# The setup block's programs moved to the head of the first expert layer, and x loaded in four transfers

## The diff under test

The setup block (`setup_phase`) and its call are gone. What each engine did in it now stands at the head of that engine's list in the first layer's block, without a common end. x comes in four transfers, batches 0, 1, 2 to 3 and 4 to 7, instead of three (0, 1 to 3, 4 to 7); the third stands between the gate weights and the up weights. The statistics of batches 4 and 5 move from ahead of the rounds into round 0, those of 6 and 7 from round 0 to round 1, and GpSimd scales 4 to 5 and 6 to 7 in two groups. ScalarE takes the upper half of the gate weights behind the columns of batch 0 and the rows of batch 1, and that of the up weights behind the rows of batch 2. VectorE takes the lower half of the up weights behind the first choice. The bias transpose writes into free columns of the bank `ps_table`. GpSimd makes `ident` and `before` ahead of the index patterns.

```diff
@@ first_ffn_phase
-    GROUPS = ((0, 1), (1, 2), (2, 4), (4, 8))
+    GROUPS = ((0, 1), (1, 2), (2, 4), (4, 6), (6, 8))
...
+        bias_cols = ps_table[:, E:E + 25]
...
@@ sync, ahead of the stores of rows
+                sp.dma_start(W["x"][:, 0, :, :], x_view[:, 0, :, :]).then_inc(W["x_first_in"], DMA)
+                sp.wait_ge(filled, 1)
+                sp.dma_start(raw_router[:, :, 0:E], a["L0_ffn_Wr"].rearrange("(p c) e -> p c e", c=C)).then_inc(router_in, DMA)
+                sp.dma_start(W["x"][:, 1, :, :], x_view[:, 1, :, :]).then_inc(W["x_second_in"], DMA)
+                half = HS // 2
+                for s in range(2):
+                    sp.dma_start(W["raw_gate"][:, :, s * half:(s + 1) * half],
+                                 a["L0_ffn_Sg"][s].rearrange("(p c) h -> p c h", c=C)).then_inc(W["gate_in"], DMA)
+                sp.dma_start(W["x"][:, 2:4, :, :], x_view[:, 2:4, :, :]).then_inc(W["x_in"], DMA)
+                for s in range(2):
+                    sp.dma_start(W["raw_up"][:, :, s * half:(s + 1) * half],
+                                 a["L0_ffn_Su"][s].rearrange("(p c) h -> p c h", c=C)).then_inc(W["up_in"], DMA)
+                sp.dma_start(W["shared_down"][:, :, :],
+                             a["L0_ffn_Sd"].rearrange("s (q p) d -> p (s q) d", p=P)).then_inc(W["down_in"], DMA)
+                sp.dma_start(W["x"][:, 4:NB, :, :], x_view[:, 4:NB, :, :]).then_inc(W["x_rest_in"], DMA)
@@ gpsimd
...
                 for b in range(NB):
                     add_masks(b)
-                    if b == 0:
-                        scale(*GROUPS[3])
+                    if b < 2:
+                        scale(*GROUPS[3 + b])
                     mark_ranks(b)
@@ tensor
+                pe.wait_ge(made, 1)
+                pe.wait_ge(b_in, 4 * DMA)
+                pe.transpose(bias_cols, bias_rows[:, :], W["ident"][0:25, 0:25]).then_inc(bias_psum, 1)
                 transposes(0)
@@ scalar
...
+                act.wait_ge(router_in, DMA)
+                act.activation(W["router"][0][:, :, :], raw_router[:, :, :], ACT.Copy).then_inc(router_hi, 1)
+                act.wait_ge(W["x_first_in"], DMA)
                 normalise(0)
+                columns_hi(0)
+                act.wait_ge(W["x_second_in"], DMA)
+                normalise(1)
                 weights_upper(W["raw_gate"], W["gate_in"], W["gate"])
-                columns_hi(0)
-                act.wait_ge(W["x_in"], DMA)
-                normalise(1)
                 read_logits_t(0)
-                weights_upper(W["raw_up"], W["up_in"], W["up"])
                 columns_hi(1)
                 read_logits(0)
+                act.wait_ge(W["x_in"], DMA)
                 normalise(2)
+                weights_upper(W["raw_up"], W["up_in"], W["up"])
@@ vector
+                dve.wait_ge(W["x_first_in"], DMA)
                 take_moments(0)
+                dve.wait_ge(router_hi, 1)
+                dve.tensor_tensor(W["router"][1][:, :, :], raw_router[:, :, :], W["router"][0][:, :, :].bitcast(F32), ALU.subtract)
+                dve.wait_ge(W["x_second_in"], DMA)
+                take_moments(1)
+                dve.wait_ge(bias_psum, 1)
+                dve.tensor_scalar(W["bias"][:, 0:H], bias_cols[:, 0:H], SCALE, None, ALU.mult)
+                dve.tensor_copy(W["bias"][:, H:25], bias_cols[:, H:25])
+                columns_lo(0)
                 dve.wait_ge(W["x_in"], DMA)
-                for b in range(1, 4):
-                    take_moments(b)
-                columns_lo(0)
+                take_moments(2)
+                take_moments(3)
                 weights_lower(0, W["raw_gate"], W["gate"])
-                dve.wait_ge(W["x_rest_in"], DMA)
-                take_moments(4)
-                take_moments(5)
-                weights_lower(1, W["raw_up"], W["up"])
                 columns_lo(1)
+                dve.wait_ge(made, 1)
                 for b in range(NB):
                     choose(b)
+                    if b == 0:
+                        weights_lower(1, W["raw_up"], W["up"])
                     if b + 2 < NB:
                         columns_lo(b + 2)
                     if b == 0:
-                        take_moments(6)
-                        take_moments(7)
+                        dve.wait_ge(W["x_rest_in"], DMA)
+                    if b < 2:
+                        take_moments(2 * b + 4)
+                        take_moments(2 * b + 5)
```

More of the change, by code:

```diff
@@ L90, in end @@
         return [self.kept.pop(n) for n in names]
[L93 to L175, removed]
@@ L914, in first_ffn_phase @@
         gather_dma = [m.sem(f"gather_dma{j}") for j in range(J)]
+        m_setup = Memory(nc, ctx, W["kept"], "setup")
+        raw_router = m_setup.sb("raw_router", [P, C, P])
+        bias_rows = m_setup.sb("bias_rows", [25, P])
+        bias_cols = ps_table[:, E:E + 25]
+        made, filled, router_in, b_in, bias_psum, router_hi, pool_done = m_setup.sems(
+            "made filled router_in b_in bias_psum router_hi pool_done")
+        x_view = a["L0_attn_x"].rearrange("b (j p) d -> p b j d", p=P)
         def bank_of(u):
@@ L1021, in gather_slots @@
                                                 bounds_check=NB * S - 1, oob_is_err=False).then_inc(slot_dma[q % SLOTBUFS], DMA)
+                pool.memset(W["ident"][:, :], 0.0).then_inc(pool_done, 1)
+                pool.memset(W["before"][:, :], 1.0).then_inc(pool_done, 1)
+                pool.memset(W["ones"][:, :], 1.0)
+                pool.memset(W["half"][:, :], -0.5)
+                pool.wait_ge(pool_done, 2)
+                pool.affine_select(out=W["ident"][:, :], in_=W["ident"][:, :], compare_op=ALU.not_equal, fill=1.0,
+                                   base=0, pattern=[[-1, P]], channel_multiplier=1)
+                pool.affine_select(out=W["before"][:, :], in_=W["before"][:, :], compare_op=ALU.is_gt, fill=0.0,
+                                   base=0, pattern=[[1, P]], channel_multiplier=-1)
+                pool.iota(W["rank_number"][:, :], pattern=[[1, CAP]], base=0, channel_multiplier=0,
+                          allow_small_or_imprecise_dtypes=True)
+                pool.iota(W["lane"][:, :], pattern=[[0, 1]], base=0, channel_multiplier=1,
+                          allow_small_or_imprecise_dtypes=True)
+                pool.iota(W["own_slot"][:, :, :], pattern=[[P, SLOTS // P]], base=TAG, channel_multiplier=1,
+                          allow_small_or_imprecise_dtypes=True)
+                pool.iota(W["row_of"][:, :, :, :], pattern=[[P * K, NB * J], [1, K]], base=-NOWHERE, channel_multiplier=K,
+                          allow_small_or_imprecise_dtypes=True)
+                pool.iota(W["first_slot_of"][:, :], pattern=[[CAP, E]], base=0, channel_multiplier=0,
+                          allow_small_or_imprecise_dtypes=True).then_inc(made, 1)
                 for first, last in GROUPS[:3]:
@@ L1298, in split_wo @@
                     act.activation(W["wo"][0][:, h, :], W["wo"][1][:, h, :].bitcast(F32), ACT.Copy).then_inc(wo_hi, 1)
+                act.wait_ge(filled, 1)
+                for first, last, name in ((0, 16, "L0_attn_bq"), (16, 20, "L0_attn_bk"), (20, 24, "L0_attn_bv")):
+                    act.dma_start(bias_rows[first:last, :], a[name].rearrange("(h p) -> h p", p=P)).then_inc(b_in, DMA)
+                act.dma_start(bias_rows[24:25, 0:E], a["L0_ffn_router_bias"].rearrange("(h p) -> h p", p=E)).then_inc(b_in, DMA)
+                act.dma_start(W["bo"][:, :], a["L0_attn_bo"].partition_broadcast(P)).then_inc(W["bo_in"], DMA)
+                act.wait_ge(router_in, DMA)
+                act.activation(W["router"][0][:, :, :], raw_router[:, :, :], ACT.Copy).then_inc(router_hi, 1)
+                act.wait_ge(W["x_first_in"], DMA)
                 normalise(0)
+                columns_hi(0)
+                act.wait_ge(W["x_second_in"], DMA)
+                normalise(1)
                 weights_upper(W["raw_gate"], W["gate_in"], W["gate"])
-                columns_hi(0)
-                act.wait_ge(W["x_in"], DMA)
-                normalise(1)
                 read_logits_t(0)
-                weights_upper(W["raw_up"], W["up_in"], W["up"])
                 columns_hi(1)
                 read_logits(0)
+                act.wait_ge(W["x_in"], DMA)
                 normalise(2)
+                weights_upper(W["raw_up"], W["up_in"], W["up"])
                 for b in range(NB):
@@ L1319, in _ @@
                         unit_tanh(b)
-                    if b == 0:
+                    if b == 1:
                         act.wait_ge(W["x_rest_in"], DMA)
@@ L1494, in y_columns_lo @@
                                       W["xt0"][0][:, :, :].bitcast(F32), ALU.subtract)
+                dve.memset(raw_router[:, :, :], 0.0)
+                dve.memset(bias_rows[:, :], 0.0).then_inc(filled, 1)
+                dve.memset(W["zeros"][:, :], 0.0)
+                dve.memset(W["mask_sum"][:, :], 0.0)
                 for n in range(2):
```

(18 more changed lines are left out.)

## The computation

```python
# x: (8, 256, 256) float32, 2048 rows of 256
x = x + 0.5 * ffn(layernorm(x), Wr, router_bias, Wg, Wu, Wd, Sg, Su, Sd)
x = x + attn(layernorm(x), Wq, bq, Wk, bk, Wv, bv, Wo, bo)   # 16 heads of 128, 4 groups
x = x + 0.5 * ffn(layernorm(x), ...the same weights...)

def ffn(x, ...):                       # N = 2048 rows, E = 64 experts, K = 4, H = 64, CAP = 64
    scores = softmax(x @ Wr + router_bias)
    top, idx = top_k(scores, K);  w = top / top.sum(-1)
    pos = rank of each (row, k) within its expert, in order of rows;  valid = pos < CAP
    xb[e, pos] = rows sent to expert e
    h = silu(xb @ Wg[e]) * (xb @ Wu[e]);  yb = h @ Wd[e]
    out = sum over k of yb[idx, pos] * w * valid
    hs = silu(x @ Sg[s]) * (x @ Su[s]);  return out + sum over s of hs @ Sd[s]
```

## The kernel as it stood

| | before |
|---|---|
| median of three runs | 837.32 us |
| the profiled execution | 840.84 us |
| its span | 839.1 us |
| TensorE matmul busy | 781.0 us (93%) |
| VectorE busy | 601.2 us (72%) |
| ScalarE busy | 520.2 us (62%) |
| GpSimd busy | 345.4 us (41%) |

### Its profile

How to read it: one execution, slowest core, us unless ns; L and a number is a source line. 1 busy time by engine, 2 the same in 40 slices (tenths; PEclk the granted TensorE clock), 3 DMA queues, 4 the chain that set the end, 5 groups by cost and what they waited for, 6 DMA issues and landing times. The chain is left out here.

```text
span 839.1 us, 19615 instructions
## 1 busy us (share of the span) xinstructions
PE 781.0 (93%) x6713; PEld 736.0 (88%) x6713; DVE 601.2 (72%) x1589; ACT 520.2 (62%) x1410; POOL 345.4 (41%) x479
## 2 busy tenths in 40 slices
PE   2997899977999999999999999999999989999895
PEld 1896778977999999999999999999999978988794
DVE  5675443566887888888888888888878864545478
ACT  3552454325877977977877877877877863245330
POOL 3677751427630364364364364454104004326500
PEclk9999999999999999999999999999999998999998
DMA  8670698535930011011000000100000009945392
GB/s 289 222 272 7 197 342 278 182 95 172 348 106 1 21 33 54 20 32 48 26 27 31 27 26 22 33 20 17 2 1 10 2 1 293 322 123 168 101 397 102
DMA packets 86195, 93.85 MB, mean 112 GB/s; under 512 B 6824, under 2 KB 78634, under 8 KB 85906
## 3 DMA queue, kind: packets, MB, share of 16 engines
q1 hardware_dynamic: 76688, 72.30, 26.4%
q0 software_dynamic: 9216, 20.17, 7.4%
q10 hardware_dynamic: 194, 0.14, 0.1%
HBM read 63.84 MB, written 38.34 MB: 122 GB/s over the span
## 5 line engine op out<-in xcount | busy, mean ns | idle before, releaser
L2103 ACT ACTIVATE attn_prob<-attn_ps_s,attn_neg_max 128x256 f32<-128x256 f32 x256 | 118.8, 472 | 24.5 <-DVE attn_neg_max L2204 24.0
L425 POOL DMA_INDIRECT slot_x<-all_route_xn,all_scatter_at x64 | 63.2, 988 | 114.6 <-DVE all_route_xn L416 96.9
L2124 ACT ACTIVATE attn_ot_hi<-attn_ps_o,all_bias 128x256 fp32r<-128x256 f32 x128 | 60.6, 474 | 64.3 <-PE attn_ps_o L62 63.5
L2209 DVE TENSOR_TENSOR attn_prob_t_lo<-attn_ps_pt,attn_prob_t_hi 128x512 fp32r<-128x512 f32 x128 | 87.3, 682 | 0.6 <-ACT attn_prob_t_hi L2111 0.5
L2204 DVE TENSOR_REDUCE attn_neg_max<-attn_ps_s 128x2 f32<-128x512 f32 x128 | 86.9, 679 | 0.0
L2230 DVE SCALAR_TENSOR_TENSOR attn_ot_lo<-attn_ps_o,all_bias,attn_ot_hi 128x256 fp32r<-128x256 f32 x128 | 61.3, 479 | 26.7 <-ACT attn_ot_hi L2124 25.7
L2000 PE MATMUL attn_ps_pt<-all_ident,attn_prob 128*128 128x128 f32 x512 | 77.2, 273 | 3.4 <-DVE attn_prob L2225 2.7
L2026 PE MATMUL attn_ps_y<-all_wo_hi,attn_ot_lo 128*128 128x256 f32 x256 | 75.7, 296 | 3.1 <-DVE attn_ot_lo L2230 3.0
L2111 ACT ACTIVATE attn_prob_t_hi<-attn_ps_pt 128x512 fp32r<-128x512 f32 x128 | 76.8, 600 | 0.4 <-PE attn_ps_pt L2000 0.4
L60 PE MATMUL attn_ps_s<-attn_keys_hi,attn_qt_lo 128*128 128x256 f32 x256 | 72.5, 283 | 0.0
L61 PE MATMUL attn_ps_o<-attn_prob_t_lo,attn_vals_hi 128*128 128x256 f32 x256 | 72.4, 283 | 0.0
(11 more groups left out here) (382 smaller groups left out, 2612.3 us busy)
## 6 DMA issues: line engine op xcount, KB each, us to landing
routed<-all_zeros SPq DMA_DIRECT2D x4, 2048.0 KB, 18.4
experts_weights<-routed SPq DMA_DIRECT2D x8, 1024.0 KB, 13.1
slot_x<-all_zeros SPq DMA_DIRECT2D x2, 2144.0 KB, 15.0
experts_slot_in<-slot_x SPq DMA_DIRECT2D x16, 268.0 KB, 2.8
ffn_weights<-in_L_ffn_Wg SPq DMA_DIRECT2D x16, 256.0 KB, 3.8
ffn_weights<-in_L_ffn_Wu SPq DMA_DIRECT2D x16, 256.0 KB, 4.4
ffn_weights<-in_L_ffn_Wd SPq DMA_DIRECT2D x16, 256.0 KB, 5.2
slot_y<-ffn_slot_out SPq DMA_DIRECT2D x16, 256.0 KB, 5.5
```

Source lines behind the costliest of these rows:

```text
L425: pool.indirect_dma_start(self.W["slot_x"], bass.IndirectOffsetOnAxis(ap=self.scatter_at[n][:, jk:jk + 1], axis=0), self.columns.xn[n][:, ...
L2103: op = act.activation(prob[c % 2][:, j, :], ps_s[c % 2][:, j, :], ACT.Exp, bias=neg_max[c % 2][:, j:j + 1], accum_out=row_sum[c % 2][:, j: ...
L2209: dve.tensor_tensor(prob_t[c % 2][1][:, :, :], ps_pt[c % 2][:, :, :], prob_t[c % 2][0][:, :, :].bitcast(F32), ALU.subtract).then_inc(pt_re ...
```

## Forecast, written ahead of the run

It took waits along the start's chain to bound the first 25 us or so, and TensorE behind that. 837.3 less 3.7 for the earlier first product plus 0.3 for added work gave 833.9 us, between 831.0 and 836.8.

## On the chip

About level: a run takes 0.31% less time than it did.

| | before | after |
|---|---|---|
| median of 22 runs each | 837.31 us (835.8 to 841.8) | 835.76 us (831.99 to 838.54) |
| ratio of the times | 1 | 0.9969, 95% interval 0.9956 to 0.9983 |
| the profiled execution | 840.84 us | 834.42 us |
| its span | 839.1 us | 832.7 us |
| TensorE matmul busy | 781.0 us | 781.5 us |

0.31% of 837.3 is 2.6 us, with an interval of 1.4 to 3.7 us. The two plain medians lie closer, 1.55 us apart, a ratio of 0.9981, which is inside the same interval. So the runs show a gain of one to four microseconds, and its size is better read from the traces. No engine has less to do, so all of it is time in which engines stood idle. The profiled pair differs by 6.4 us, which is more than the many runs show. The traces tell where the rest comes from, further down.

A forecast was written before the change was run, and what follows sets the result against it.

The forecast's parts named there:

- The allowance of 0.3 us: Added to the forecast time for one more GpSimd scaling group and 2 us of VectorE statistics in round 1.
- the start is a chain in which nothing is saturated: First 25 us or so: each engine waits for the chain from x's first batch to the router product, then split weights.
- TensorE is the bound behind it: From 30 to 60 us TensorE is full, so an earlier start should be kept to the end if the rounds feed it.
- the first statistics waited because the block waited for the bias transpose: Setup block: first batch lands at about 3.6 us, statistics start at 8.48, since VectorE first ends the block.
- the statistics could start near 3.7, the rows near 6.6 and the router product near 10.3 us: Head of the kernel: the router product moves from 15.05 to about 10.3 us, 4.7 us earlier.
- the first gate and up product would start at 18.5 us: TensorE's first gate and up product, at 22.24 us before, waits for both lower halves and comes 3.7 us earlier.
- the clock would rise as late after the start as before: TensorE's clock after the start: the rise keeps its delay, with no time taken off the gain.
- one more scaling group costs some 3 us on GpSimd: Extra GpSimd work of some 3 us; with VectorE's moved statistics it takes 0.3 us off the gain.
- The way to the other side: Round 1: extra scaling delays masks and ranks by 3 us or more, TensorE stops, 838.5 us; slower by over 0.5%: 0.07.

## Review

### Why the direction came out as forecast, and which terms were off

The measured ratio is 0.9969 (0.9956 to 0.9983), some 2.6 us of 837.3. The plain medians, 837.31 and 835.76 us, lie 1.55 us apart. The forecast was 833.9 us, 3.4 us faster.

The main cause: TensorE's first gate and up product, and with it all that follows in the routing rounds, starts earlier. It does so for two reasons. The first statistics no longer wait for a setup block's common end (8.48 to 3.55 us). And the statistics of batches 4 and 5 no longer stand ahead of up's lower half, where VectorE would now have to wait for the last transfer of x, which lands near 16 us. Both are needed for the full gain:

- With the statistics of batches 4 to 7 put back ahead of up's lower half, and scaled in one group, VectorE stood 2.30 us at that transfer. The product started at 21.56 us instead of 19.26, and the time was 837.85 us, ratio 1.0000 (0.9979 to 1.0020).
- With the block removed and the old order kept it was 837.27 us, ratio 0.9983 (0.9964 to 1.0003). Its trace was 1.2 us ahead in the routing rounds where the whole change was 2.2 ahead; the interval of the runs tells it neither from the whole change nor from no change.
- With the block kept and everything else changed it was 843.26 us, ratio 1.0066 (1.0044 to 1.0089). Of this loss the trace shows 2.15 us in the rounds; the rest is open.

In the traces the sum was 3.0 us gained at the product, 0.7 lost up to the first ranks and 0.1 in the rounds, so 2.2 us. The forecast had 3.7, nothing and 0.3. The allowance of 0.3 us was for something that hardly came, and that it made up for part of the other two is luck. Step by step:

- That the start is a chain in which nothing is saturated, and that TensorE is the bound behind it: right. TensorE was busy 9.86 us of 10 and 20.00 of 20 in the stretches from 30 to 60 us after the change, and its shift of 2.27 us at 28.81 us was still 2.24 us at 80.28.
- That the first statistics waited because the block waited for the bias transpose: right for the profiled execution, where VectorE copied the biases until 7.63 us and went on at 8.02. It is not all that the common end waits for. In a second execution of the same kernel the biases were copied at 6.64 us and VectorE still left the block only at 7.45, 0.53 us behind the end of SyncE's last issue of a transfer. With the block kept and everything else changed, the biases were copied at 5.87 us and VectorE left at 8.17, again 0.53 us behind SyncE. The timing points to SyncE's issues as the second cause, and no run isolates it. If it is, an earlier bias transpose alone would have ended the block near 7.4 us instead of 8.0, an estimate from the end of the issues at 6.83 us and these 0.53.
- That the statistics could start near 3.7, the rows near 6.6 and the router product near 10.3 us, the last since the copy of the gate weights no longer stands before the first columns: right, at 3.55, 6.78 and 10.46. In the kernel before this copy cost nothing, since ScalarE still stood 0.27 us for TensorE behind it. With the block removed and the old order kept, it held the columns back: it waited 2.06 us for the gate weights, and the router product came at 12.21 us.
- That the first gate and up product would start at 18.5 us by statistics 12.2, scaling 3.0, rows 1.1, upper half 1.0 and lower half 1.2: the links were right, each named by the trace's waits, and their sum was mis-sized by 0.8 us. It started at 19.26. The statistics of batches 2 and 3 ended at 12.69 instead of 12.2, since their transfer (512 KB, issued at 3.95, 6.7 us) held VectorE until 10.65. The links behind them took 6.57 us (12.69 to 19.26) instead of 6.3, with the hand-offs between engines that the sum left out. So 3.0 us were gained there, and not 3.7; in a second pair of executions it was 2.55 (21.68 to 19.13). With the upper half of up made ahead of the rows of batch 2, the product started at 17.96 us and the kernel took 833.28 us, ratio 0.9952 (0.9929 to 0.9975) to before. So it was these halves that held the product in the changed kernel.
- That the clock would rise as late after the start as before: this is the step that failed. The profile lists a granted clock of 1.00 for this stretch, but the matmuls of both kernels follow each other every 0.21 us at first (256 columns, the level of 1.2 GHz) and every 0.12 us later (2.4 GHz). The rise came 2.1 us after the first product before and 3.9 us after it in the changed kernel, near 24.4 and 23.2 us. So 15 of the unit's 24 matmuls started before the rise instead of 10, and from the product to the first ranks it took 5.06 us against 4.35. In a second execution of each it was 4.90 against 4.64, with 13 and 12 matmuls. The gain of 2.98 us at the product is thus 2.27 at the ranks (2.55 and 2.29 in the second pair). Over eight traces the rise came 1.4 to 4.4 us behind the product, in no order of the starts. The kernel with the earliest product of all, at 17.96 us, had 12 matmuls before it. So the start does not fix the rise, and whether the change itself delays it stays open. The Trainium skill (TensorE: Matmul & The Clock Gate, Part 1) says that how many matmuls run at the low level can differ from run to run for the same kernel; the second executions agree, with 13 instead of 15 after the change and 12 instead of 10 before it.
- That one more scaling group costs some 3 us on GpSimd, and that 0.3 us come off for it and the moved statistics: both were set too high. Two groups of two batches took 2.05 and 2.04 us (from 25.47 and 33.60) where one of four took 2.71 (from 27.74): 1.4 us more. From the first ranks to 60 us the one listed wait of TensorE on VectorE, 1.6 us, is there before the change too, and its shift fell by 0.07 us over these rounds.
- The way to the other side, a round stretched by 3 us with TensorE stopped in it, did not come: the list of waits of the trace after has none of TensorE from 30 to 60 us.

TensorE at the change of spacing, in the trace before and then in the trace after:

```profile
24.09 0.41 PE L62 MATMUL ffn_ps_gate_up<-ffn_xt_hi,all_up_hi 128*128 128x256 f32 x1
24.31 0.31 PE L60 MATMUL ffn_ps_gate_up<-ffn_xt_hi,all_up_lo 128*128 128x256 f32 x1
24.46 0.28 PE L61 MATMUL ffn_ps_gate_up<-ffn_xt_lo,all_up_hi 128*128 128x256 f32 x1
24.58 0.28 PE L62 MATMUL ffn_ps_gate_up<-ffn_xt_hi,all_up_hi 128*128 128x256 f32 x1
```

```profile
22.87 0.41 PE L61 MATMUL ffn_ps_gate_up<-ffn_xt_lo,all_gate_hi 128*128 128x256 f32 x1
23.09 0.32 PE L62 MATMUL ffn_ps_gate_up<-ffn_xt_hi,all_gate_hi 128*128 128x256 f32 x1
23.25 0.28 PE L60 MATMUL ffn_ps_gate_up<-ffn_xt_hi,all_gate_lo 128*128 128x256 f32 x1
23.36 0.28 PE L61 MATMUL ffn_ps_gate_up<-ffn_xt_lo,all_gate_hi 128*128 128x256 f32 x1
```

The starts are 0.22 and 0.15 us apart, then 0.12, before the change, and 0.22 and 0.16, then 0.11, after it. Since the listed clock is 1.00 throughout, the spacing tells the level here, and the listed clock doesn't.

### What to carry to other kernels

When a start is made earlier, follow the chain to the first instruction of the engine that bounds what comes next, and look for every wait on the way: here 4.9 us at the head were 4.6 at the router product, 3.0 at the first dense product and 2.3 at the end of it, because a later transfer, a serial chain of four hand-offs and the clock each took their part. Look at a second execution before a few tenths are given a cause: the kernel before moved by 0.56 us at its first product by itself. A common end of all engines can have more than one wait behind it, so ask which one comes next when the last one is gone. Parts of such a change can be worth nothing or less than nothing alone: an order laid out for a start at 3.6 us cost 0.66% (0.44 to 0.89) when the start stayed at 8.6. And an idle stretch on the engine that feeds the chain, here 2.06 us on ScalarE, shows at once what can be moved into it.

### What the runs showed of the hardware

GpSimd's tiny operation on the variances (128 by 4) took 1.12 us in the changed kernel when VectorE was at the lower half of the gate weights (12.60 us, 1.19 long, both inputs in SBUF), and 0.23 to 0.24 us otherwise. It ended at 13.90, 0.11 us behind VectorE's end at 13.79:

```profile
12.60 1.19 DVE L1340 TENSOR_TENSOR all_gate_lo<-all_raw_gate,all_gate_hi 128x1024 fp32r<-128x1024 f32 x1
12.78 1.12 POOL L916 TENSOR_SCALAR ffn_variance<-ffn_moments 128x4 f32<-128x4 f32 x1 [4.25 <-DVE ffn_moments L1335]
```

In the kernel before, the same instruction of VectorE (14.91 us, 1.22 long) met another operation of the scaling, which took 1.11 us instead of 0.20. In the kernel with up's upper half first, a mask operation took 1.58 us instead of 0.67 while VectorE made the lower half of up. The Trainium skill (SBUF — State Buffer, Who interferes with whom) says that a VectorE instruction with two SBUF inputs contends with a GpSimd instruction that reads SBUF, and that the port pair which the two share is locked by one of them at a time; the traces agree, with 1.12 against 0.24 us. No run took this overlap away, so what it costs the whole is not measured; it stood in the scaling of batches 2 and 3, which the first product waited for.
